# The last pair's causal attention in two halves: tokens 0 to 191 beside the gathers of its third tile, the rest behind them

## The chip, the cores and the metric

The kernel runs on one core of one Trainium2 chip. The metric is the device time of one execution in microseconds. The profile comes from one execution recorded by the hardware profiler.

## The reference

Thirty-two samples go through a two-level network of float32 layers. A tokenizer (four spectral convolutions of 64 x 64 images) gives 64 tokens a sample, and with 128 tokens of text each sample has 192 tokens of 64 features. Three residual layers follow (a recurrent step, a mixture of experts, an attention), and then a residual layer with a memory looked up by product keys. The last one is what the change is about:

```python
kv_scores, indices = _pk(x, Wq_pk, pk_keys)      # 16 entries per token and head, softmaxed
ind = indices + offsets[None, None, :, None]
k = jnp.einsum('bnhk,bnhkd->bnhd', kv_scores, keys_table[ind])
v = jnp.einsum('bnhk,bnhkd->bnhd', kv_scores, values_table[ind])
sim = jnp.einsum('bihd,bjhd->bhij', q, k)
sim = jnp.where(causal, sim, neg)
attn = jax.nn.softmax(sim, axis=-1)
out = jnp.einsum('bhij,bjhd->bhid', attn, v)
out = out.transpose(0, 2, 1, 3).reshape(b, n, HEADS * DIM)
return out @ Wo
```

Each token fetches 16 rows of 128 numbers (a key and a value) for each of 8 heads, weights and adds them, and then attends to itself and the earlier tokens of its own sample.

## The kernel before

Samples go in 16 pairs. A pair has 384 tokens, which are three tiles of 128 (NT3 = 3): tokens 0 to 191 are the first sample, 192 to 383 the second. Three pairs are in work at a time: the front of pair i+1 (layers and search for entries), the rows of pair i (gathers), the back of pair i-1 (causal attention).

**Rows.** One row is one tile and one head, so a pair has 24, numbered 0 to 23, and rows 0 to 15 belong to tiles 0 and 1. GpSimd (POOL) issues 16 indirect DMAs a row (`pool_gather`, L670) into a ring of four buffers, GATH, and runs through all pairs by itself: it waits for the indices of a tile and for the buffer (`gather_free`). ScalarE (ACT) multiplies the 16 slices by their weights (`a_consume`, L886), VectorE (DVE) adds them into KV (`v_consume`, L893) and so frees the buffer.

**Back.** `t_back`, `a_back` and `v_back` are its parts on TensorE (PE), ACT and DVE. Steps of it are: KV is turned by PE (L1274, six groups, "kv") and copied to KVT by ACT and DVE (L961); the queries are multiplied by PE (L1285) and copied (L1040 on ACT, L922 on DVE); values times output weights are made by PE (L1293, three groups, one a tile) and copied by ACT (L1045) into VW. Then come six blocks of 64 queries, nb = 0 to 5: three for the first sample with 64, 128 and 192 keys, and three for the second. A block has scores (`sims`, L1302, two halves), mask and maximum (L932, L935, DVE), exponentials (L1054, ACT), scaling by the sum (`v_scale5`, L955), turning (`turnp`, L1312 and L1313), a copy (`a_pt`, L1083), the products (`outs`, L1323) and the addition to the residual (`v_out5`, L949). The banks PB2 and PB3 of PSUM go round by counted semaphores: BACK lists who uses each bank in which order.

**Order.** No scheduler sets the order. Every engine has one instruction stream, and `weave` merges the sections of a round into it: each section yields marks, STEPS gives them durations, and chains that stand in one window are merged in proportion. Windows follow each other on every engine. An engine executes its stream strictly in this order, so a waiting instruction holds up all behind it. The last two calls in `rounds` are for the end: the round with i = 15 has a window with the first three steps of the back of pair 14, one with rows 0 to 10, one with the rest of the back of pair 14 beside rows 11 to 23, and `keep_x` (copies of what the back of pair 15 reads: XC and NT2, L900 and L901). Then comes the whole back of pair 15 alone.

## Time and profile before

| | us |
|---|---|
| median of 3 runs | 8628.49 |
| lowest, highest run | 8618.34, 8636.04 |
| profiled execution, its own time | 8612.81 |
| span of its trace | 8611.0 |
| POOL busy in the span | 5939.7 (69%) |

The page gives, for each engine, the time in which it executed, and then the chain of work that ended last: at each step what released it. On this page POOL has 60% of that chain and PE 13%. The rest of the reading is of the last 250 us, with the timeline of each engine (start, duration, instructions, and in brackets what the engine was idle for) and tables of busy time for stretches. Row n of pair 15 is recognised by ACT's group of 16 multiplications: row 23 is the last, and the rows are some 20 us apart.

### The profile page before, as it was taken

The numbers are of one execution on the slowest core, as the hardware profiler recorded it, in microseconds if no ns is written. First come the engines' busy times: TensorE is split into PE (matmuls) and PEld (weight loads), VectorE is DVE, ScalarE is ACT, GpSimd is POOL, SyncE is SP. The second block draws the span as 40 slices with busy tenths as digits, with TensorE's granted clock in tenths as the row PEclk, the third lists the DMA queues.
The fourth block names the chain that finished last, engine by engine and source line by source line (L and its number), as shares of the span: only waits on it lengthen the run. The fifth ranks groups of instructions, "written<-read, shape, count | busy, mean of one in ns | idle before, by whom it ended". The sixth has DMA issues, their size and how long they took to land.

```text
span 8611.0 us, 111801 instructions
## 1 busy us (share of the span) xinstructions
PE 6113.0 (71%) x30064; PEld 4613.3 (54%) x30064; DVE 4933.1 (57%) x16123; ACT 3291.5 (38%) x9885; POOL 5939.7 (69%) x6159
## 2 busy tenths in 40 slices
PE   6868979787877879787887879687887865242104
PEld 5547756666565646666565646566565643121103
DVE  1246484848575674847575674847566573736422
ACT  1213334444434344444443444344443443333222
POOL 0007667777777777777777777777777777777774
PEclk7766666666666666566656666566666665555555
DMA  1102222222222222222222222222222222121111
GB/s 30 17 7 68 52 52 59 60 59 60 63 60 61 60 57 61 60 60 60 63 60 60 60 58 61 58 62 60 63 60 58 59 58 53 51 54 51 53 53 32
DMA packets 660625, 471.63 MB, mean 55 GB/s; under 512 B 560624, under 2 KB 561008, under 8 KB 659632
## 3 DMA queue, kind: packets, MB, share of 16 engines
q0 software_dynamic: 196608, 403.05, 17.7%
q1 hardware_dynamic: 463344, 60.87, 4.5%
q8 instruction: 268, 4.39, 0.2%
q14 instruction: 405, 3.32, 0.1%
...
## 4 chain that ended last, share of the span: by engine, by line
POOL 60%; issue 20%; PE 13%; DVE 4%; SPq 1%; DVEq 1%; ACT 1%; DMA 1%; POOLq 0%; ACTq 0%
POOL GATH L670 60%; PE MM L457 3%; PE MM L472 1%; DVE KV L893 1%; PE PB L1205 1%; PE PB L1193 1%; PE MM L493 1%; PE MM L496 1%; PE MM L409 1%; PE TP L466 1%; PE PB L1141 1%; PE PB L1213 0%; PE PB L1172 0%; PE MM L432 0%; SPq L625 0%
## 5 line engine op out<-in xcount | busy, mean ns | idle before, releaser
L670 POOL DMA_INDIRECT GATH<-in_table,IDX x6144 | 5933.5, 966 | 2579.3 <-issue 2491.8
L886 ACT ACTIVATE GATH<-GATH,WT 128x128 f32<-128x128 f32 x6144 | 1883.3, 390 | 1961.1 <-DMA GATH<-in_table,IDX 1960.2
L893 DVE TENSOR_REDUCE KV<-GATH 128x128 f32<-128x2048 f32 x384 | 1392.8, 3627 | 1223.3 <-ACT GATH L886 1215.6
L457 PE MATMUL MM<-SPEC,SW 128*128 128x8 f32 (+1 forms) x8800 | 1153.5, 288 | 101.8 <-DMA SW<-in_sw 70.2
L457 PEld LDWEIGHTS MM<-SPEC,SW 128*128 128x128 f32 (+1 forms) x8800 | 1146.3, 248 | 139.4 <-issue 137.1
L566 DVE COPY TURN<-TP 80x512 f32<-80x512 f32 (+1 forms) x512 | 345.3, 684 | 451.1 <-PE TP L489 277.5
L1323 PE MATMUL PB<-AREA 128*64 128x64 f32 (+1 forms) x2304 | 317.5, 298 | 361.6 <-ACT AREA L1083 361.4
L409 PE MATMUL MM<-F,TURN 128*128 128x80 f32 x2048 | 367.2, 339 | 195.2 <-DVE TURN L566 191.3
L1323 PEld LDWEIGHTS PB<-AREA 128*64 128x64 f32 (+1 forms) x2304 | 255.3, 192 | 443.0 <-issue 395.0
L409 PEld LDWEIGHTS MM<-F,TURN 128*128 128x128 f32 x2048 | 337.8, 250 | 247.6 <-issue 186.8
L525 ACT ACTIVATE U<-MM 128x320 f32<-128x320 f32 (+1 forms) x416 | 218.7, 526 | 644.3 <-PE MM L409 390.9
L496 PEld LDWEIGHTS MM<-G,TURN 80*128 80x128 f32 x2048 | 315.0, 222 | 242.9 <-issue 125.2
L570 DVE COPY TURN<-TP 128x512 f32<-128x512 f32 (+1 forms) x320 | 216.9, 682 | 359.4 <-PE TP L466 212.2
L496 PE MATMUL MM<-G,TURN 80*128 80x128 f32 x2048 | 320.3, 307 | 69.0 <-DVE TURN L566 69.0
L493 PE MATMUL MM<-IMG,CONV 128*128 128x512 f32 x512 | 326.6, 725 | 29.0 <-ACT IMG L525 29.0
L472 PE MATMUL MM<-G,TURN 40*128 40x128 f32 x1280 | 300.4, 408 | 62.9 <-DVE TURN L570 62.7
L525 ACT ACTIVATE IMG<-MM,CONV 128x512 f32<-128x512 f32 x256 | 174.8, 684 | 434.8 <-PE MM L496 433.2
L472 PEld LDWEIGHTS MM<-G,TURN 40*128 40x128 f32 x1280 | 269.3, 304 | 111.1 <-issue 89.2
L1141 PE MATMUL PB<-NTR,W1E 104*128 104x384 f32 x512 | 279.6, 684 | 36.8 <-ACT AREA L984 36.8
L525 ACT ACTIVATE SPEC<-MM 128x160 f32<-128x160 f32 x320 | 95.1, 297 | 547.4 <-PE MM L457 308.0
L1205 PE MATMUL PB<-KT,AREA 64*128 64x192 f32 x768 | 260.2, 513 | 50.9 <-ACT AREA L1007 38.2
L869 DVE TENSOR_REDUCE PF<-SEARCH 128x16 f32<-128x800 f32 (+1 forms) x288 | 268.0, 931 | 30.7 <-issue 8.1
...
## 6 DMA issues: line engine op xcount, KB each, us to landing
...
CONV<-in_cwb SPq DMA_DIRECT2D x128, 4.0 KB
CONV<-in_cwb SPq DMA_DIRECT2D x128, 0.1 KB
...
```

The costliest lines, as they stand in the source:

```text
L409: m = e.matmul(p[:, 80 * j:80 * j + 80], TURN[:, c % 2, 128 * j:128 * j + 128], F1[:, :], start=True, stop=True)
L457: m = e.matmul(pv[r, :, k, :], SW[r, half, k % HM, w:w + WID * beside], Sv[r, :, c * MODES + k, :], start=True, stop=True)
L472: m = e.matmul(p[:, 128 * a:128 * a + 128], TURN[0:40, i % 2, 128 * a:128 * a + 128], G3[:, :], start=True, stop=True)
L493: e.matmul(p[:, :], CONV[:, 0:128], IMG[:, q, 512 * c:512 * c + 512], start=True, stop=False, skip_group_check=True)
L496: m = e.matmul(p[:, 128 * j:128 * j + 128], TURN[0:80, (CHUNKS + c) % 2, 128 * j:128 * j + 128], G4[:, :], start=False, stop=True, skip_gr ...
L525: e.activation(dst, MM[n % 2][src] if not callable(src) else src(MM[n % 2]), func, **kw).then_inc(mm_out, 1)
L670: e.indirect_dma_start(GATH[:, r, k, :], None, table, bass.IndirectOffsetOnAxis(IDX[:, u // H, u % H, k:k + 1], 0)).then_inc(gath[r], 16)
L886: m = e.activation(GATH[:, r, k, :], GATH[:, r, k, :], ACT.Copy, scale=WT[:, u // H, u % H, k:k + 1])
L893: e.tensor_reduce(KV[:, u // H, :, u % H, :], GATH[:, u % RING, :, :].rearrange("p k (c d) -> p c d k", c=2), AX.X, ALU.add).then_inc(S["g ...
L1141: e.matmul(PB[2 + n % 2][:, 0:TOK], W1[:, 128 * n:128 * n + 128], NTR[:, :], start=True, stop=True).then_inc(full["front", 2 + n % 2], 1)
L1205: m = e.matmul(PB[2 + n % 2][:, SEQ * a:SEQ * a + SEQ], QT[:, b, r, 2 * c:2 * c + 2, :], KT[:, SEQ * b:SEQ * b + SEQ], start=True, stop=True)
L1323: m = e.matmul(o, PT[0:p0 + hi - lo, slot(c, p0), 64 * h:64 * h + 64], VW[0:p0 + hi - lo, t, h, :], start=(h == 0 and c == 0), stop=(h == ...
```

## The change

The back of the last pair gets a plan of its own, "last" (LAST for the banks, STEPS, and `t_last`, `a_last`, `v_last`, `sp_last`), and `last_round` takes the place of both final calls. Its windows are: the first three steps of the back of pair 14; the rest of it beside rows 0 to 12; `keep_x`; rows 13 to 15; steps 0 to 11 of "last" beside rows 16 to 20; rows 21 to 23; steps 12 and on of "last". Steps 0 to 11 do tiles 0 and 1: four of the six groups that turn KV, all queries, two of the three groups of VW, and the blocks nb = 0 to 2 up to their results. Steps 12 and on turn the last two groups of KV (which hold tile 2), make the third group of VW, and do the blocks nb = 3 to 5. A second count of `weighted` tells PE when tile 2 is there. Nothing is computed twice or left out, and the rounds before the last are as they were.

```diff
+LAST = [("kvA", 2, 2), ("kvB", 3, 2), ("q5A", 2, 2), ("q5B", 3, 2), ("vwA", 2, 2), ("s5A", 2, 3), ("s5B", 3, 3),
+        ("kvC", 2, 1), ("kvD", 3, 1), ("vwC", 2, 1), ("s5C", 2, 3), ("s5D", 3, 3), ("pt0", 0, 6), ("out", 1, 6)]
...
+LATE = 12
+
+
+def last_round():
+
+
+    return [[[("back", 0, BACK_IN)]],
+            [[("back", BACK_IN, len(STEPS["back"]))], whole("hold") + [("rows", 0, 13)]],
+            [whole("keep_x")],
+            [[("rows", 13, 2 * H)]],
+            [[("last", 0, LATE)], [("rows", 2 * H, 2 * H + 5)]],
+            [[("rows", 2 * H + 5, NT3 * H)]],
+            [[("last", LATE, len(STEPS["last"]))]]]
...
 
+        def sp_last(e, i):
+            yield 18.2
+            e.wait_ge(*event("out_sb", i, 1))
+            e.dma_start(out[bass.ds(i * TOK, TOK), :].rearrange("(t p) d -> p t d", p=128), OUTB[:, :, :]).then_inc(S["stored"], 16)
...
 
-        def v_out5(e, i, nb):
-            e.wait_ge(*filled("back", i, "out", nb))
+        def v_last(e, i):
+            yield 0
+            e.drain().then_inc(S["weighted"], 1)
+            for n in range(2):
+                yield n + 0.5
+                e.wait_ge(*filled("last", i, "kvB", n))
+                kvt_out(e, 2 * n + 1).then_inc(empt["back", 3], 1)
+            e.wait_ge(*filled("last", i, "kvA", 1))
+            for n in range(2):
+                yield 3.5 + 2 * n
+                e.wait_ge(*filled("last", i, "q5B", n))
+                for s in range(2):
+                    ins = e.tensor_scalar(Q5[:, 2 * n + 1, :, s, :], PB[3][:, 0:TOK].rearrange("p (n q) -> p n q", n=6), PICK[:, s:s + 1], None, ALU.mult)
+                ins.then_inc(empt["back", 3], 1)
+            for b in range(2):
+                if b:
+                    yield LATE
+                    e.drain().then_inc(S["weighted"], 1)
+                    yield LATE + 0.5
+                    e.wait_ge(*filled("last", i, "kvD", 0))
+                    kvt_out(e, 5).then_inc(empt["back", 3], 1)
+                at0 = LATE + 2 if b else 8
+                for n in range(6 * b, 6 * b + 6):
+                    yield at0 + 0.4 + n // 2 % 3
+                    nb, ib, half = n // 2, n // 2 % 3, n % 2
+                    name = ("s5A", "s5B")[half]
+                    jn = 64 * (ib + 1)
+                    s = PB[bank("back", name)][:, 0:384].rearrange("p (a t) -> p a t", t=SEQ)
+                    e.wait_ge(*filled("last", i, *late(name, nb, 3)))
+                    fence(e)
+                    e.copy_predicated(s[:, :, jn - 64:jn], LATER[:, :].rearrange("p (o c) -> p o c", o=1).to_broadcast([128, 2, D]),
+                                      NEG[:, 0:1].rearrange("p (a b) -> p a b", b=1).to_broadcast([128, 2, D])); e.drain()
+                    sl = nb % 2
+                    e.tensor_reduce(NM5[:, sl, 2 * half:2 * half + 2], s[:, :, 0:jn], AX.X, ALU.max, negate=True).then_inc(S["maxed5"], 1)
+                    if half == 0 and ib > 0: v_scale5(e, i, nb - 1, "last")
+                    if half == 0 and ib > 1: v_out5(e, i, nb - 2, "last")
+                yield at0 + 3.3
+                v_scale5(e, i, 3 * b + 2, "last")
+                v_out5(e, i, 3 * b + 1, "last")
+                yield at0 + (3.9 if b == 0 else 4)
+                v_out5(e, i, 3 * b + 2, "last")
+            e.drain().then_inc(S["out_sb"], 1)
...
+        def a_last(e, i):
+            for n in range(2):
+                yield n + 0.5
+                e.wait_ge(*filled("last", i, "kvA", n))
+                kvt_out(e, 2 * n).then_inc(empt["back", 2], 1)
+            for n in range(2):
+                yield 3.3 + 2 * n
+                e.wait_ge(*filled("last", i, "q5A", n))
+                for s in range(2):
+                    ins = e.activation(Q5[:, 2 * n, :, s, :], PB[2][:, 0:TOK].rearrange("p (n q) -> p n q", n=6), ACT.Copy, scale=PICK[:, s:s + 1])
+                ins.then_inc(empt["back", 2], 1)
+            def vw_out(t):
+                e.wait_ge(*filled("last", i, *late("vwA", t, 2)))
+                e.activation(VW[:, t, :, :].rearrange("p h d -> p (h d)"), PB[2][:, :], ACT.Copy).then_inc(empt["back", 2], 1)
+            for t in range(2):
+                yield 6.5 + t
+                vw_out(t)
+            for b in range(2):
+                if b:
+                    yield LATE + 0.5
+                    e.wait_ge(*filled("last", i, "kvC", 0))
+                    kvt_out(e, 4).then_inc(empt["back", 2], 1)
+                    yield LATE + 1.5
+                    vw_out(2)
+                at0 = LATE + 2 if b else 8
+                for n in range(6 * b, 6 * b + 6):
+                    yield at0 + 0.6 + n // 2 % 3
+                    half, nb = n % 2, n // 2
+                    jn = 64 * (nb % 3 + 1)
+                    if half == 0 and nb >= 2: e.wait_ge(*emptied("last", i, "pt0", nb - 2))
+                    e.wait_ge(*event("maxed5", i, n + 1))
+                    for a in range(2):
+                        hp = 2 * half + a
+                        ins = e.activation(P5[:, nb % 2, hp, 0:jn], PB[2 + half][:, SEQ * a:SEQ * a + jn], ACT.Exp, bias=NM5[:, nb % 2, hp:hp + 1], accum_out=DEN5[:, nb % 2, hp:hp + 1])
+                    ins.then_inc(empt["back", 2 + half], 1)
+                    if half == 1 and nb % 3 >= 1:
+                        yield at0 + 0.8 + nb % 3
+                        a_pt(e, i, nb - 1, "last")
+                yield at0 + 3.6
+                a_pt(e, i, 3 * b + 2, "last")
...
-                e.wait_ge(*emptied("back", i, "pt0", nb))
-                if nb == 0: e.wait_ge(*emptied("back", i, "vwA", 2))
+                e.wait_ge(*emptied(kind, i, "pt0", nb))
+                if kind == "last" and nb in (0, 3): e.wait_ge(*emptied(kind, i, *(("vwC", 0) if nb else ("vwA", 1))))
+                elif nb == 0: e.wait_ge(*emptied(kind, i, "vwA", 2))
...
-
+            return kv, vw, sims, turnp, outs
+
+        def t_last(e, i):
+            kv, vw, sims, turnp, outs = t_back_parts(e, i, "last")
+            yield 0
+            e.wait_ge(*event("weighted", i, 1))
+            for n in range(4):
+                yield n // 2
+                kv(n)
+            for n in range(4):
+                yield 2 + n
+                name = ("q5A", "q5B")[n % 2]
+                e.wait_ge(*free("last", i, name, n // 2))
+                fence(e)
+                e.matmul(PB[2 + n % 2][:, 0:TOK], WQ5[:, 128 * n:128 * n + 128], NTC[:, :], start=True, stop=True).then_inc(full["back", 2 + n % 2], 1)
+            yield 6
+            e.wait_ge(*emptied("last", i, "kvA", 1)); e.wait_ge(*emptied("last", i, "kvB", 1))
+            for t in range(2):
+                yield 6 + t
+                vw(t)
+            e.wait_ge(*emptied("last", i, "q5A", 1)); e.wait_ge(*emptied("last", i, "q5B", 1))
+            for b in range(2):
+                if b:
+                    yield LATE
+                    e.wait_ge(*event("weighted", i, 2))
+                    kv(4); kv(5)
+                    yield LATE + 1
+                    e.wait_ge(*emptied("last", i, "kvC", 0)); e.wait_ge(*emptied("last", i, "kvD", 0))
+                    vw(2)
+                at0 = LATE + 2 if b else 8
+                yield at0
+                sims(6 * b); sims(6 * b + 1)
+                for ib in range(3):
+                    nb = 3 * b + ib
+                    yield at0 + 0.5 + ib
+                    if ib < 2: sims(2 * nb + 2); sims(2 * nb + 3)
+                    yield at0 + 0.7 + ib
+                    turnp(nb)
...
                 run(a_round(layers=False), i, GROUPS, None)
-            run(a_round(layers=False, front=False), PAIRS - 1, None, None)
-            run([[whole("back")]], PAIRS, None, None)
```

On ACT, around row 20 of pair 15 (GATH<-GATH,WT are the row's multiplications, L1083 or L1198 is `a_pt`, L1054 or L1169 an exponential). Before:

```order
L886 ACTIVATE GATH<-GATH,WT 128x128 [waits kept_wt,gathered0]
L886 ACTIVATE GATH<-GATH,WT 128x128 x7
L1054 ACTIVATE AREA1,DEN5<-PB2,NM5 128x128 [waits maxed5,back_out0]
L1054 ACTIVATE AREA1,DEN5<-PB2,NM5 128x128
L1054 ACTIVATE AREA1,DEN5<-PB3,NM5 128x128 [waits maxed5]
L1054 ACTIVATE AREA1,DEN5<-PB3,NM5 128x128
L886 ACTIVATE GATH<-GATH,WT 128x128 x8
L1083 ACTIVATE AREA4<-PB0 64x512 [waits back_full0]
```

With the change:

```order
L916 ACTIVATE GATH<-GATH,WT 128x128 x4
L1198 ACTIVATE AREA4<-PB0 64x512 [waits back_full0]
L916 ACTIVATE GATH<-GATH,WT 128x128 [waits kept_wt,gathered0]
L916 ACTIVATE GATH<-GATH,WT 128x128 x3
L1169 ACTIVATE AREA1,DEN5<-PB2,NM5 128x192 [waits maxed5,back_out0]
L1169 ACTIVATE AREA1,DEN5<-PB2,NM5 128x192
L1169 ACTIVATE AREA1,DEN5<-PB3,NM5 128x192 [waits maxed5]
L1169 ACTIVATE AREA1,DEN5<-PB3,NM5 128x192
L916 ACTIVATE GATH<-GATH,WT 128x128 x4
L1198 ACTIVATE AREA4<-PB0 128x512 [waits back_full0]
L916 ACTIVATE GATH<-GATH,WT 128x128 x8
L1198 ACTIVATE AREA4<-PB0 128x512 [waits back_full0]
```

Before, this row stands beside block nb = 4 of pair 14; now it holds the exponentials of nb = 2 of pair 15 and the copies of its blocks 1 and 2.

On DVE, the end of the back of pair 14 before (L955 scales block 5, L949 adds, L893 reduces rows 21 to 23, L900 and L901 are `keep_x`):

```order
L954 RECIPROCAL DEN5<-DEN5 128x4 [waits back_out3,back_out2]
L955 TENSOR_TENSOR AREA1<-AREA1,DEN5 128x768
L949 TENSOR_TENSOR OUTB<-XC,PB1 64x64 [waits back_full1]
L893 TENSOR_REDUCE KV<-GATH 128x2x64 [waits multiplied]
L949 TENSOR_TENSOR OUTB<-XC,PB1 64x64 [waits back_full1]
L893 TENSOR_REDUCE KV<-GATH 128x2x64 [waits multiplied]
L900 COPY XC<-XK 128x192
L901 COPY NT2<-NT2 64x384
```

With the change, the end of the first half of pair 15 (L1029 scales block 2) and what stands behind it:

```order
L1028 RECIPROCAL DEN5<-DEN5 128x4 [waits back_out3,back_out2]
L1029 TENSOR_TENSOR AREA1<-AREA1,DEN5 128x768
L1022 TENSOR_TENSOR OUTB<-XC,PB1 64x64 [waits back_full1]
L923 TENSOR_REDUCE KV<-GATH 128x2x64 [waits multiplied]
L1022 TENSOR_TENSOR OUTB<-XC,PB1 64x64 [waits back_full1]
L923 TENSOR_REDUCE KV<-GATH 128x2x64 [waits multiplied] x3
L1035 COPY KVT<-PB3 128x4x128 [waits back_full3]
L1005 COPY_PREDICATED PB2<-LATER,NEG 128x2x64 [waits back_full2]
```

The copies of `keep_x` stood behind row 23 and stand behind row 12 now; behind row 23 comes the one copy of KVT that needs tile 2.

On PE, from the last products of pair 14 into the back of pair 15, before:

```order
L1323 MATMUL PB1<-AREA3,AREA4 64x64 [waits back_out0]
L1323 MATMUL PB1<-AREA3,AREA4 64x64 x15
L1274 MATMUL PB2<-IDB,KV 128x128 [waits weighted,back_out2]
L1274 MATMUL PB2<-IDB,KV 128x128 x3
L1274 MATMUL PB3<-IDB,KV 128x128 [waits back_out3]
L1274 MATMUL PB3<-IDB,KV 128x128 x3
L1274 MATMUL PB2<-IDB,KV 128x128 [waits back_out2]
L1274 MATMUL PB2<-IDB,KV 128x128 x3
L1274 MATMUL PB3<-IDB,KV 128x128 [waits back_out3]
L1274 MATMUL PB3<-IDB,KV 128x128 x3
L1274 MATMUL PB2<-IDB,KV 128x128 [waits back_out2]
L1274 MATMUL PB2<-IDB,KV 128x128 x3
```

With the change, from the last products of nb = 2 of pair 15 into its second half:

```order
L1423 MATMUL PB1<-AREA3,AREA4 64x64 [waits back_out0]
L1423 MATMUL PB1<-AREA3,AREA4 64x64 x15
L1386 MATMUL PB2<-IDB,KV 128x128 [waits weighted,back_out2]
L1386 MATMUL PB2<-IDB,KV 128x128 x3
L1386 MATMUL PB3<-IDB,KV 128x128 [waits back_out3]
L1386 MATMUL PB3<-IDB,KV 128x128 x3
L1392 MATMUL PB2<-WO5,KVT 128x128 [waits back_out2,back_out3]
L1392 MATMUL PB2<-WO5,KVT 128x128 x3
L1401 MATMUL PB2<-KVT,AREA2 128x64 [waits back_out2]
L1401 MATMUL PB2<-KVT,AREA2 128x64
```

Before, six groups of transposes follow, then queries, three groups of VW and six blocks. With the change two groups of transposes and one of VW stand before the scores of nb = 3.

## Rows read from the trace of the kernel before

**Rows 1.** Stretches: span, busy time (and instructions) of each engine, clock, DMA.
```profile
8300.00:8400.00 100.00, 17.05 (x72) 14.36 (x72) 24.71 (x24) 29.61 (x103) 75.62 (x81) 0.50 0.20 53
8529.00:8611.00 82.00, 58.58 (x296) 45.88 (x296) 20.41 (x52) 20.35 (x67) 0.00 (x0) 0.62 0.01 2
```

**Rows 2.** Timeline of POOL, gathers of pair 15: start us, us, instruction, idle before.
```profile
8411.05 1.67 POOL L670 DMA_INDIRECT GATH<-in_table,IDX  x1 [0.30 <-issue]
...
8489.18 1.60 POOL L670 DMA_INDIRECT GATH<-in_table,IDX  x1 [0.31 <-issue]
...
8518.55 0.94 POOL L670 DMA_INDIRECT GATH<-in_table,IDX  x1 [0.30 <-issue]
```

**Rows 3.** Timeline of DVE, from row 15 of pair 15 to its back.
```profile
8364.66 3.58 DVE L893 TENSOR_REDUCE KV<-GATH 128x128 f32<-128x2048 f32 x1 [15.08 <-ACT GATH L886]
...
8391.52 0.69 DVE L955 TENSOR_TENSOR AREA<-AREA,DEN 128x512 f32<-128x512 f32 x1
...
8410.94 0.96 DVE L955 TENSOR_TENSOR AREA<-AREA,DEN 128x768 f32<-128x768 f32 x1
...
8446.29 3.61 DVE L893 TENSOR_REDUCE KV<-GATH 128x128 f32<-128x2048 f32 x1 [17.31 <-ACT GATH L886]
...
8525.90 3.58 DVE L893 TENSOR_REDUCE KV<-GATH 128x128 f32<-128x2048 f32 x1 [14.78 <-ACT GATH L886]
...
8529.84 0.36 DVE L901 COPY NT<-NT 64x384 f32<-64x384 f32 x1
8532.40 0.69 DVE L961 COPY KVT<-PB 128x512 f32<-128x512 f32 x1 [2.20 <-PE PB L1274]
```

**Rows 4.** Timeline of ACT: rows 17, 21 and 23, then a copy of queries.
```profile
8399.92 4.78 ACT L886 ACTIVATE GATH<-GATH,WT 128x128 f32<-128x128 f32 x16 [13.37 <-DMA GATH<-in_table,IDX]
...
8480.43 4.78 ACT L886 ACTIVATE GATH<-GATH,WT 128x128 f32<-128x128 f32 x16 [13.18 <-DMA GATH<-in_table,IDX]
...
8521.09 4.78 ACT L886 ACTIVATE GATH<-GATH,WT 128x128 f32<-128x128 f32 x16 [14.03 <-DMA GATH<-in_table,IDX]
...
8538.59 1.05 ACT L1040 ACTIVATE AREA<-PB,PICK 128x384 f32<-128x384 f32 x2 [1.06 <-PE PB L1285]
```

**Rows 5.** Timeline of PE, back of pair 15.
```profile
8530.42 5.13 PE L1274 MATMUL PB<-IDB,KV 128*128 128x128 f32 x24 [19.57 <-DVEq L911]
...
8539.90 1.54 PE L1293 MATMUL PB<-WO,KVT 128*128 128x128 f32 x8 [0.31 <-ACT AREA L1040]
...
8545.04 2.05 PE L1293 MATMUL PB<-WO,KVT 128*128 128x128 f32 x8 [0.78 <-ACT AREA L1045]
8547.98 1.94 PE L1302 MATMUL PB<-KVT,AREA 128*128 128x64 f32 x8 [0.89 <-ACT AREA L1045]
...
8553.76 1.03 PE L1313 MATMUL PB<-IDB,AREA 128*64 128x128 f32 x4 [0.89 <-DVE AREA L955]
...
8557.70 2.93 PE L1302 MATMUL PB<-KVT,AREA 128*128 128x192 f32 x8
...
8572.67 6.50 PE L1323 MATMUL PB<-AREA 128*64 128x64 f32 x32 [1.25 <-ACT AREA L1083]
...
8582.29 1.94 PE L1312 MATMUL PB<-IDB,AREA 128*64 128x128 f32 x8 [1.12 <-DVE OUTB L949]
...
8586.87 2.23 PE L1302 MATMUL PB<-KVT,AREA 128*128 128x192 f32 x8
8590.96 1.06 PE L1312 MATMUL PB<-IDB,AREA 128*64 128x128 f32 x8 [1.86 <-DVE OUTB L949]
...
8594.03 5.89 PE L1323 MATMUL PB<-AREA 128*64 128x64 f32 x32 [1.45 <-ACT AREA L1083]
```

**Rows 6.** A stretch of the back of pair 15; PEclk is the column behind POOL.
```profile
8535.00:8540.00 5.00, 4.17 (x13) 1.63 (x14) 2.21 (x4) 2.52 (x5) 0.00 (x0) 1.00 0.00 0
```

**Rows 7.** Timeline of SP's DMA queue, the end.
```profile
8608.78 0.38 SPq L658 DMA_DIRECT2D out<-OUTB  x1
```

120 lines of the change are left out of this document (68 added, 52 removed).

## The prediction, made before the change was run

> **What bounds the kernel now.** I read the table of stretches and then the timeline of each engine, all of them at the end of the span, because the change touches nothing before the last round. First the table of stretches [rows 1]: beside the rows of pair 15 POOL is busy 75.6 of 100 us, and in the last 82 us not at all. Then the timeline of POOL [rows 2]: each indirect DMA is followed by the next after 0.30 us, which makes 1.25 us a gather and 20 us a row of 16, and the bracket says that the 0.30 us wait for nothing. So up to the last gather at 8518.55 the end is set by POOL alone. ACT and DVE are idle 13 us and more before each row [rows 3, 4]: they wait for data, they don't make it late. After the last gather the chain is ACT's multiplication of row 23 (8521.09), DVE's sum (8525.90 to 8529.48), and then the whole back of pair 15, alone, to the store [rows 3, 4, 5, 7]. PE works 58.58 of these 82 us [rows 1], but no engine is saturated: each step waits for the step before. This serial tail of 81.5 us (8529.48 to 8611.0) is what the change cuts, and since POOL needs nothing of it, half of it has free room beside the gathers.
>
> **What is moved off the end.** Steps 0 to 11 need tiles 0 and 1 only, rows 0 to 15, and DVE has these at 8364.66 + 3.58 = 8368.2 [rows 3]. What is left behind row 23 I build from rows of the old tail, as a new chain from 8529.48:
> 1. To PE's first transposes. Before they came at 8530.42, of which two copies of `keep_x` are the part up to 8530.20 (8529.84 + 0.36) and the hand-over 0.22. The copies now stand behind row 12. Start: 8529.48 + 0.22 = 8529.70.
> 2. Two groups of KV instead of six. The first two groups of before are the same two steps: from 8530.42 to the end of DVE's copy at 8532.40 + 0.69 = 8533.09, which is 2.67 us [rows 3, 5]. Now 8532.37.
> 3. Hand-over to the one group of VW: 0.26 us, as from ACT's copy (8538.59 + 1.05) to PE at 8539.90 [rows 4, 5]. Now 8532.63.
> 4. One group of VW, its copy and the hand-over to the scores: 8547.98 - 8545.04 = 2.94 us [rows 5]. Now 8535.57. All four query products and two groups of VW are gone from here.
> 5. Scores of nb = 3 and 4, mask, exponentials, scaling, up to the turning of nb = 3. In the old tail this took 16.7 us, because the products of nb = 1 and 2 lay between, 6.50 us for the latter [rows 5]. The new order has nothing between, as in the first block of the old tail: 8553.76 - 8547.98 = 5.78 us. The shapes are those of nb = 0 and 1, and nb = 3 and 4 have the same. Now 8541.35.
> 6. From the turning of nb = 3 to the end nothing changes in the order: 8582.29 to 8611.0, 28.71 us [rows 5, 7]. Now 8570.06.
> The span thus loses 40.94 us. That is half of the tail, since blocks of both samples are alike.
>
> **What is added beside the gathers.** Its cover is this. Alone, the first half took from 8530.42 to 8572.67 + 6.50 = 8579.17, or 48.8 us, with two score groups of nb = 3 among it [rows 5]. Now it lies between 8368.2 and the moment at which ACT has to take row 21, 8480.43 [rows 4], which leaves 112 us; it is spread over rows 16 to 20, in five periods of 20 us. In the order of ACT the last pieces stand within and behind row 20: four multiplications, exponentials of nb = 2, four more, a copy, eight more, a copy. None of their waits depends on a later row: PE and DVE can finish what ACT waits for with the rows up to 20. I estimate the end of the products of nb = 2 from the landing of row 20 at 8460.4 (one period before 8480.43): 4.78 us of multiplications, some 4 us of exponentials and copies, two turnings and one product at 1.9 us each, and 6.50 us, together 21 us if nothing overlaps, about 8481. Only DVE's last addition is behind that, and it stands ahead of the sum of row 21, which isn't due before 8485. So the rows aren't held: cost 0. Without this cover it would be the 31 us and more worked out below.
>
> The back of pair 14 moves from rows 11 to 23 to rows 0 to 12. It has 13 rows as before, POOL issues there at the same pace, and its three first steps are where they were; SP's store of pair 14 goes out earlier, in a queue with nothing else in it. Cost 0.
>
> **The port between DVE and POOL** is the one price that I see. Two gathers of the last 110 us took 1.67 and 1.60 us instead of 0.94 [rows 2], and the first began 0.11 us after the start of a scaling over 768 elements, at 8410.94 [rows 2, 3]. A scaling over 512 elements at 8391.52 had no such effect [rows 3]: no gather began in it. The change puts three more scalings beside the gathers (256, 512 and 768 elements) and two copies. Bounds: 0, and the length of all of them, which is at most 0.69 x 2 + 0.96 for the scalings and 8530.20 - 8529.48 = 0.72 for the copies, 3.1 us; below zero nothing is possible, as POOL has no stalls to lose. I take 0.4 us, about one hit of 0.7 in two chances. The Trainium skill (page "SBUF — State Buffer", section "SBUF: two separate sides") says that DVE operations in a two-port mode, or with two SBUF inputs against a reading GpSimd, lock the port that GpSimd also needs, and that descriptors written by GpSimd wait for it. It speaks against moving work beside gathers, and by it the sum would be up to 2.7 us worse; the 1.67 us row agrees with a lock, the gathers beside the 512-element scaling show that not every operation is paid.
>
> **The sum.** 40.94 - 0.4 = 40.5 us off a profiled time of 8612.81, so 8572.3 for such an execution. The profiled execution lies 15.7 us below the median of the three runs, which spread over 17.7 us; I take the difference off the median: 8628.5 - 40.5 = 8588.0 us, 0.47% faster.
>
> **Rivals.**
> (a) TensorE's clock. In the old tail it was granted 1.00, 2.4 GHz, in 8535 to 8540 [rows 6], after PE had become busy at 8530.42 behind 19.57 us idle; other parts ran at 0.50, 1.2 GHz. Item 6 contains fast pieces: 2.23 us for scores over 192 keys against 2.93, 1.06 for turning against 1.94, 5.89 for products against 6.50 [rows 5]. The shorter tail has the same gaps but at other moments. If it never gets the high clock, add 0.70 + 0.88 + 0.61 = 2.2 us, with their like 3 us: 8591. If it has more of it, about 3 us less. This lies in my range.
> (b) The rows are held. If the first half were stretched by waits, ACT would reach row 21 late. Rows 21 and 22 land 40.7 and 20.6 us before row 23, and need 4.78 us each, so a delay up to 40.7 - 9.6 = 31 us past 8480 is caught up; from there each us counts. For it: PE, ACT and DVE change hands some thirty times in five rows, more than twice as densely as in the back of pair 14. Against it: the 21 us above. With a delay of 50 us the gain would be 21 us: 8607.
> (c) The change doesn't do what it says: a wait for tile 2 stands in the first half (a bank shared with a late step, a count too high), so it runs behind row 23 too. The orders show the only wait for `weighted` in its second count behind the products of nb = 2. It would leave 8628.
> (d) Slower than before: the ring. Row 23 may only be gathered when row 19 has been summed. That was at 8446.29 + 3.61 = 8449.90 [rows 3], and row 23's first gather was issued at 8518.55 - 15 x 1.25 = 8499.8 [rows 2], so there are 50 us of slack. DVE's sum of row 19 now stands behind mask and scaling of nb = 1, which wait for PE. Held by more than 50 us POOL would stop, above 50 + 40.5 = 90 us the kernel would lose, and at 108 us it would be slower by 0.2%: 8646. Since even the whole first half takes 48.8 us alone, I give it little.
>
> **Chances and range.** The forecast with the spread of the clock (a) 0.88, rows held 0.06, no effect 0.04, the ring 0.02. The range: clock and port give -3 to +6 us about 8588, and the median of a few runs can lie 9 us to either side, as the three shown do; together 8575 to 8604. Rival (b) begins at its upper end. A measurement of this kernel tells about 0.2%, 17 us, from no change. The gain is 2.3 times that, so faster 0.92; some of (b) and all of (c) fall within it, 0.06; slower 0.02.
>
> **What would show it.** Right: the last gather is issued at about 8519, row 23 is multiplied about 2.5 us after it, and from the end of its sum to the end of the span there are 40.6 us instead of 81.5; two groups of L1274's transposes, one of VW, no queries and three blocks behind it; products of nb = 2 finished at about 8481; POOL's idle time 0.30 us throughout. Step 5 is wrong if PE's turning of nb = 3 comes over 13 us after its transposes. Rival (b) would show as ACT's row 21 to 23 starting late behind their DMAs, (d) as a gather that waits for DVE's sum, (a) as PEclk 0.50 from 8530 on. The forecast is wrong if the last row is processed later than 8526, or if the runs drift by more than the three of before.

## The result, and the profile after

The changed kernel takes 8589.24 us (median of six runs, 8583.50 to 8591.69) beside 8631.33 us for the kernel before (six runs, 8618.34 to 8640.72). The ratio is 0.995, 95% interval 0.994 to 0.9961. Forecast were 8588.0 us in a range of 8575 to 8604 and a gain of 40.5 us. The medians differ by 42.1 us.

The profiled executions seem to say less: the span fell from 8611.0 to 8585.5, by 25.5 us. POOL's first gather shows why the two spans must not be compared as wholes. The columns here and in the fences behind are start, us, engine, line, operation, buffers, count, and in brackets the idle time before with its releaser. The first fence is of after, the second of before:

```profile
643.73 1.09 POOL L700 DMA_INDIRECT GATH<-in_table,IDX  x1 [636.96 <-issue]
...
8067.16 0.26 DVE L930 COPY XC<-XK 128x192 f32<-128x192 f32 x1 [0.17 <-issue]
```

```profile
631.65 1.09 POOL L670 DMA_INDIRECT GATH<-in_table,IDX  x1 [624.89 <-issue]
...
8051.41 0.26 DVE L900 COPY XC<-XK 128x192 f32<-128x192 f32 x1 [0.17 <-issue]
```

The same code took 12.1 us longer up to the first gather, and at the start of the last round after was 15.8 us late (8067.16 against 8051.41; I take the copy `XC<-XK` of that round's start as the mark, DVE in both). From that mark on two executions can be laid side by side. Up to the end of row 23's sum it took 478.07 us before and 478.09 after; from there to the end of the span 81.52 and 40.25. So the whole gain, 41.3 us, lies in the tail, where it was forecast. (That the stretch before it agrees to 0.02 us is in part chance: two differences of 0.8 us cancel in it, see the port below.)

The stretches of the changed kernel (100 us beside pair 15's rows, then the tail; columns are busy us and number of instructions of each engine, then PEclk, DMA share and GB/s) against [rows 1]:

```profile
8320.00:8420.00 100.00, 8.25 (x23) 5.19 (x24) 20.89 (x11) 24.83 (x82) 75.61 (x81) 0.50 0.20 53
8545.00:8585.50 40.50, 28.09 (x152) 23.29 (x152) 8.62 (x23) 9.00 (x31) 0.00 (x0) 0.61 0.01 3
```

PE's busy time in the tail fell from 58.58 to 28.09 us. POOL beside the rows is at 75.61 of 100, as before. Now each engine from the time at which the first half meets the rows to the end. POOL, against [rows 2], with the two gathers that DVE lengthened and the last one of the kernel:

```profile
8446.17 1.10 POOL L700 DMA_INDIRECT GATH<-in_table,IDX  x1 [0.30 <-issue]
...
8480.09 1.32 POOL L700 DMA_INDIRECT GATH<-in_table,IDX  x1 [0.30 <-issue]
...
8534.24 0.95 POOL L700 DMA_INDIRECT GATH<-in_table,IDX  x1 [0.30 <-issue]
```

DVE, against [rows 3]:

```profile
8446.03 0.43 DVE L1029 TENSOR_TENSOR AREA<-AREA,DEN 128x256 f32<-128x256 f32 x1
...
8479.64 0.96 DVE L1029 TENSOR_TENSOR AREA<-AREA,DEN 128x768 f32<-128x768 f32 x1
...
8483.31 3.63 DVE L923 TENSOR_REDUCE KV<-GATH 128x128 f32<-128x2048 f32 x1
8493.26 0.21 DVE L1022 TENSOR_TENSOR OUTB<-XC,PB 64x64 f32<-64x64 f32 x1 [6.32 <-PE PB L1423]
8501.56 3.58 DVE L923 TENSOR_REDUCE KV<-GATH 128x128 f32<-128x2048 f32 x1 [8.08 <-ACT GATH L916]
...
8541.67 3.58 DVE L923 TENSOR_REDUCE KV<-GATH 128x128 f32<-128x2048 f32 x1 [16.52 <-ACT GATH L916]
8547.42 0.69 DVE L1035 COPY KVT<-PB 128x512 f32<-128x512 f32 x1 [2.17 <-PE PB L1386]
```

ACT, against [rows 4]:

```profile
8476.41 1.27 ACT L916 ACTIVATE GATH<-GATH,WT 128x128 f32<-128x128 f32 x4 [13.43 <-DMA GATH<-in_table,IDX]
8477.59 0.40 ACT L1169 ACTIVATE AREA<-PB,NM 128x192 f32<-128x192 f32 x1
...
8485.51 1.07 ACT L1198 ACTIVATE AREA<-PB 128x512 f32<-128x512 f32 x2 [2.24 <-PE PB L1412]
8496.75 4.78 ACT L916 ACTIVATE GATH<-GATH,WT 128x128 f32<-128x128 f32 x16 [10.16 <-DMA GATH<-in_table,IDX]
...
8536.86 4.78 ACT L916 ACTIVATE GATH<-GATH,WT 128x128 f32<-128x128 f32 x16 [15.32 <-DMA GATH<-in_table,IDX]
```

PE and the store on SP's queue, against [rows 5, 7]:

```profile
8486.73 6.50 PE L1423 MATMUL PB<-AREA 128*64 128x64 f32 x32 [1.25 <-ACT AREA L1198]
8545.44 1.94 PE L1386 MATMUL PB<-IDB,KV 128*128 128x128 f32 x8 [52.22 <-DVEq L992]
8548.21 2.05 PE L1392 MATMUL PB<-WO,KVT 128*128 128x128 f32 x8 [0.83 <-DVE KVT L1035]
8551.04 1.94 PE L1401 MATMUL PB<-KVT,AREA 128*128 128x64 f32 x8 [0.78 <-ACT AREA L1149]
...
8556.89 1.94 PE L1411 MATMUL PB<-IDB,AREA 128*64 128x128 f32 x8 [0.89 <-DVE AREA L1029]
...
8565.49 1.06 PE L1411 MATMUL PB<-IDB,AREA 128*64 128x128 f32 x8 [1.86 <-DVE OUTB L1022]
...
8568.56 5.91 PE L1423 MATMUL PB<-AREA 128*64 128x64 f32 x32 [1.46 <-ACT AREA L1198]
...
8579.35 3.64 PE L1423 MATMUL PB<-AREA 128*64 128x64 f32 x32 [1.38 <-ACT AREA L1198]
```

```profile
8583.33 0.38 SPq L684 DMA_DIRECT2D out<-OUTB  x1
```

Read from top to bottom: row 20 lands, and ACT takes its first four multiplications at 8476.41, then the exponentials of nb = 2 at 8477.59. PE's products of nb = 2 run from 8486.73 to 8493.23 and DVE adds them at 8493.26. Row 21 is taken at 8496.75 directly behind its DMA, so nothing holds it. PE then stands idle for 52.22 us until 8545.44, 0.19 us behind the sum of row 23 (8541.67 + 3.58 = 8545.25). The last gather (8534.24) is followed by ACT's row 23 after 2.62 us; before, these were 2.54 us. From there on the chain is two groups of transposes, one of VW and three blocks.

### The profile page after: what moved, and what is told of

The parts are those of the page before. It is cut to its first block, busy times and chain, and to the rows that moved or that the text cites. A ratio compares the mean times of both kernels' runs of the same rounds, so it can differ in the third digit from the quotient of the medians.

```text
span 8585.5 us, 111803 instructions
## 1 busy us (share of the span) xinstructions
PE 6138.6 (71%) x30064; PEld 4636.8 (54%) x30064; DVE 4933.7 (57%) x16123; ACT 3293.3 (38%) x9885; POOL 5943.7 (69%) x6159
## 4 chain that ended last, share of the span: by engine, by line
POOL 59%; issue 20%; PE 14%; DVE 4%; SPq 1%; DVEq 1%; ACT 1%; DMA 1%; POOLq 0%; ACTq 0%
POOL GATH L700 59%; PE MM L477 3%; PE MM L492 1%; DVE KV L923 1%; PE PB L1320 1%; PE PB L1308 1%; PE PB L1256 1%; PE PB L1287 1%; PE MM L429 1%; PE MM L513 1%; PE MM L516 1%; PE PB L1328 1%; PE MM L452 1%; PE TP L486 1%; SPq L371 0%
## 5 line engine op out<-in xcount | busy, mean ns | idle before, releaser
L1386 PE MATMUL PB<-IDB,KV 128*128 128x128 f32 x384 | 82.9, 388 | 297.3 <-DVEq L941 153.5
```

## The experiments

All comparisons of places are made between the last round's start, the end of row 23's sum and the end of the span. The following table has them for every profiled execution, in us; "landing" is ACT's first multiplication of row 23.

| kernel | first gather | round start | start to last sum | last sum to end | landing to end | start to end |
|---|---|---|---|---|---|---|
| before | 631.65 | 8051.41 | 478.07 | 81.52 | 89.91 | 559.59 |
| before_again | 631.58 | 8048.44 | 478.08 | 80.98 | 89.37 | 559.06 |
| move_only | 632.50 | 8061.92 | 477.46 | 83.82 | 92.21 | 561.28 |
| after | 643.73 | 8067.16 | 478.09 | 40.25 | 48.64 | 518.34 |
| after_again | 632.79 | 8060.85 | 477.96 | 39.39 | 47.78 | 517.35 |
| after_third | 633.28 | 8067.45 | 478.01 | 42.24 | 50.63 | 520.25 |
| beside_19_23 | 632.55 | 8060.22 | 479.04 | 45.84 | 56.35 | 524.88 |
| beside_21_23 | 632.16 | 8058.56 | 480.28 | 51.86 | 63.83 | 532.14 |
| warm_pe | 632.11 | 8049.30 | 477.32 | 37.78 | 46.28 | 515.10 |
| four_early | 630.38 | 8057.25 | 476.80 | 31.75 | 40.14 | 508.55 |
| four_early_b | 634.01 | 8056.27 | 476.68 | 34.65 | 43.04 | 511.33 |
| four_early_warm | 634.22 | 8070.39 | 477.59 | 33.82 | 42.29 | 511.41 |
| port | 631.12 | 8069.77 | 483.49 | 42.24 | 50.64 | 525.73 |

**The changed kernel and the old one again.** No edit. after_again and after_third are the changed kernel, before_again is the old one.

> The changed kernel again, unaltered, for a second trace and runs beside those of the others. In its first trace the sum of row 23 ended at 8545.25 and the span at 8585.5, a tail of 40.3 us, while the first gather of all began 12 us later than in the trace of before (643.7 against 631.7). Theory: the tail is 40.3 us again to 0.3 us, and the start differs by some us from run to run, so the median is 8589 and the gain over the kernel before 40 to 42 us. Rival: the later start belongs to the changed kernel, then the first gather begins at 643 to 644 again, and the tail's gain is 12 us more than the time shows.

> The changed kernel once more, beside the two better ones. Theory: 0.995 of the kernel before again, tail 39.4 to 40.3 us. Rival: the ratio depends on the chip or the session by more than 0.1%, then it leaves 0.994 to 0.996.

> The kernel before, unaltered, for a second trace. Measured from the copy of XC that opens the last round, the first trace had the last sum end after 478.1 us and the span after 559.6 us; the tail was 81.5 us. Theory: 478 and 560 to 562 us again, while the first gather and the start of the round move by up to 15 us from run to run. Rival (the last round itself varies as much as the whole): over 3 us away from 478, then the gain measured in that stretch is no better known than the total.

after_again: 8579.73 us (five runs, 8571.97 to 8584.11), ratio 0.9955 [0.9942, 0.9969]. after_third: 8585.62 (five runs), 0.9956 [0.9942, 0.9969]. before_again: one run, 8609.3. The first gather was at 632.79 and 633.28 in the repeats of after, 631.58 in that of before: the 643.73 of the first trace was that execution's and not the change's. It isn't all of the spread: from the first gather to the round start passed 7417 to 7439 us, in code that is the same in all of them (7419.8 and 7416.9 in before, 7423.4, 7428.1 and 7434.2 in after).

A part of this is not chance. Over the gathers that nothing lengthens, some 5,700 in each trace, one begins on average 1.2484 us behind the one before it in both traces of before, and 1.2505 to 1.2508 us in all three of after, in move_only, port and four_early_warm; warm_pe, both kernels "beside" and both traces of four_early are at 1.2483 or 1.2484. The pace thus goes with the program and not with the execution. The difference of 0.0022 us is worth some 12 us over the 5,350 such gathers in the middle of the kernel (an estimate, the one times the other), and the edits touch nothing there. The pace is not the whole of it either, as four_early and the two "beside" took 7422 to 7428 us at the short pace. Why a program has the one or the other wasn't tried. It means that a difference of whole times below some 10 us can't be put down to an edit of the last round.

Of the expectations, the tail of "40.3 us again to 0.3 us" came as 39.39 and the median of 8589 as 8579.73, with a gain of 36.3 us and not 40 to 42; the third trace's tail left its 39.4 to 40.3 us upwards, at 42.24, while its ratio stayed in the stated bounds; and before_again ended 559.06 us behind the mark, a little less than the 560 to 562 expected. The tail is 39.4 to 42.2 us in three traces of one kernel. Why it varies at all shows in TensorE's rows of after_again, to be held against the same steps of after above:

```profile
8559.19 1.94 PE L1411 MATMUL PB<-IDB,AREA 128*64 128x128 f32 x8 [1.23 <-DVE OUTB L1022]
...
8563.50 5.23 PE L1423 MATMUL PB<-AREA 128*64 128x64 f32 x32 [1.38 <-ACT AREA L1198]
...
8573.61 2.05 PE L1423 MATMUL PB<-AREA 128*64 128x64 f32 x32 [1.38 <-ACT AREA L1198]
```

Turning of nb = 4 takes 1.94 us where after had 1.06, its products 5.23 instead of 5.91, the last products 2.05 instead of 3.64. The number of instructions is the same; where the high clock falls differs: in after it was granted 0.84 on the mean of 8560 to 8570 and 0.50 in 8570 to 8580, in after_again 0.67 and 0.84. In after_third these three steps took 1.94, 6.50 and 3.64 us, and its tail is the longest.

**The move without the division.** The back of pair 14 and the copies move as in the change, pair 15's back stays whole behind row 23:

```diff
             [whole("keep_x")],
-            [[("rows", 13, 2 * H)]],
-            [[("last", 0, LATE)], [("rows", 2 * H, 2 * H + 5)]],
-            [[("rows", 2 * H + 5, NT3 * H)]],
-            [[("last", LATE, len(STEPS["last"]))]]]
+            [[("rows", 13, NT3 * H)]]]
...
             run(last_round(), PAIRS - 1, None, None)
+            run([[whole("back")]], PAIRS, None, None)
```

> Only the moving: the back of pair 14 beside rows 0 to 12 and the copies of keep_x behind row 12, but the back of pair 15 whole and undivided behind row 23, as in the kernel before. Theory (the gain is the division alone): the tail behind the last sum is 81.5 - 0.7 = 80.8 us, the time 8630, the same as before within 5 us. Rival (the moving itself gives or costs something, by the gathers or the ring): the last gather comes earlier or later by several us against the first gather of pair 15, and the time leaves 8622 to 8638.

8615.01 us (ten runs), ratio 0.9998 [0.9989, 1.0008]. Start to end is 561.28 us, beside 559.06 and 559.59 before. So the move costs nothing that can be seen up to the last sum (477.46), and gives nothing. Its tail was expected at 80.8 us, since the two copies no longer stand in it, and took 83.82, 2.3 to 2.8 us more than in before. Against the expectation it is 3.0 us more, of which 1.35 lie behind the last instruction: from SP's issue of the store to the end it took 3.57 us (8619.63 to 8623.2), where it is 2.17 to 2.24 in the other twelve traces. Another 1.4 is TensorE slower in the first 13 us (the last two query products took 1.62 us instead of 0.88, the first VW 2.08 instead of 1.54). The gain of the change is that of the division.

**How much cover the first half needs.** The first half beside rows 19 to 23, then beside rows 21 to 23 alone:

```diff
-            [[("rows", 13, 2 * H)]],
-            [[("last", 0, LATE)], [("rows", 2 * H, 2 * H + 5)]],
-            [[("rows", 2 * H + 5, NT3 * H)]],
+            [[("rows", 13, 19)]],
+            [[("last", 0, LATE)], [("rows", 19, 24)]],
```

(beside_21_23 has 21 in both places.)

> The same two halves, but the first lies beside rows 19 to 23 instead of 16 to 20, so nothing separates it from the last row. Theory: what the trace of the changed kernel shows about its last shared row (landing 8476.41, its sum 2.1 us late, products of nb = 2 finished at 8493.23, 16.8 us after the landing) now happens to row 23: PE can begin the second half only 16.8 us after the landing instead of 8.6 us, so the end is 8 us later than in the changed kernel, 8597. Rival (a) the rows are held much more, POOL stops or rows queue up: 8610 or more. Rival (b) the distance is not needed: 8589.

> The first half lies beside rows 21 to 23, the last three. Alone it took 48.8 us, and from the landing of row 21 to that of row 23 there are 40 us. In the variant beside rows 19 to 23 the end came 56.4 us behind the landing of row 23, in the kernel with the change 47.8 and 48.6 us. Theory (only what is left behind the landing of row 23 counts): the products of nb = 2 end 20 to 28 us behind this landing, and the span 59 to 67 us behind it. Rival (no cover at all, the waits of ACT and DVE on each row stretch the half beyond its 48.8 us and hold the rows): over 80 us, as in the kernel before (89.9 us).

TensorE around the end of the first half, in beside_19_23 and then in beside_21_23. L1422 are products, L1385 the transposes that begin the second half:

```profile
8539.06 6.50 PE L1422 MATMUL PB<-AREA 128*64 128x64 f32 x32 [1.25 <-ACT AREA L1197]
8546.00 1.94 PE L1385 MATMUL PB<-IDB,KV 128*128 128x128 f32 x8 [0.44 <-DVEq L991]
```

```profile
8543.66 6.50 PE L1422 MATMUL PB<-AREA 128*64 128x64 f32 x32 [1.25 <-ACT AREA L1197]
8550.60 1.94 PE L1385 MATMUL PB<-IDB,KV 128*128 128x128 f32 x8 [0.44 <-DVEq L991]
```

In both, products of nb = 2 end far behind the landing of row 23 (8545.56, 8550.16), and the second half starts 0.44 us after them: now that wait ends last, not row 23's sum (8539.26 and 8538.84). From landing to end it is 56.35 us, 5.7 to 8.6 more than in the three traces of after, and 63.83, 13.2 to 16.0 more. The theory gets both. In beside_21_23 the last sum comes 11.97 us behind the landing instead of 8.39, because ACT and DVE do steps of the half in between. Row 23 itself lands no later than in after (468.3 us behind the mark, there 469.7), so the rows aren't held, and these 3.6 us are part of the 63.83, not on top of them. Yet the medians of beside_19_23 (8579.74, ratio 0.9956 [0.9941, 0.9971]) and of after_again in the same comparison (8579.73) are equal. By the whole time the second rival (the distance is not needed) would have won, and the 8597 us expected were missed by 17. Four and five runs, each 10 to 12 us wide, didn't show the 5.7 to 8.6 us that the trace shows; the two profiled executions differ by 6.9 us (8586.93 and 8580.02). beside_21_23 had one run, 8592.49.

**One block more beside the gathers.** `EARLY = 4` blocks instead of three, beside rows 16 to 21; two blocks are left for the tail. The rest of the edit replaces 3 by `EARLY` in counts and due times:

```diff
-LAST = [("kvA", 2, 2), ("kvB", 3, 2), ("q5A", 2, 2), ("q5B", 3, 2), ("vwA", 2, 2), ("s5A", 2, 3), ("s5B", 3, 3),
-        ("kvC", 2, 1), ("kvD", 3, 1), ("vwC", 2, 1), ("s5C", 2, 3), ("s5D", 3, 3), ("pt0", 0, 6), ("out", 1, 6)]
+EARLY = 4
+LAST = [("kvA", 2, 2), ("kvB", 3, 2), ("q5A", 2, 2), ("q5B", 3, 2), ("vwA", 2, 2), ("s5A", 2, EARLY), ("s5B", 3, EARLY),
+        ("kvC", 2, 1), ("kvD", 3, 1), ("vwC", 2, 1), ("s5C", 2, 6 - EARLY), ("s5D", 3, 6 - EARLY), ("pt0", 0, 6), ("out", 1, 6)]
...
-LATE = 12
+LATE = 9 + EARLY
...
-            [[("last", 0, LATE)], [("rows", 2 * H, 2 * H + 5)]],
-            [[("rows", 2 * H + 5, NT3 * H)]],
+            [[("last", 0, LATE)], [("rows", 2 * H, 2 * H + 6)]],
+            [[("rows", 2 * H + 6, NT3 * H)]],
```

> Block nb = 3 is moved into the first part too: its 64 queries and keys are tokens 192 to 255, which lie in tile 1, so it needs nothing of tile 2. The first part now lies beside rows 16 to 21. Theory (a chain without cover): from the trace of the changed kernel the scores that follow VW start 5.8 us before the turning, and from the turning of nb = 4 (8565.49) to the end there are 20.0 us, so the tail is 6.1 + 5.8 + 20.0 = 31.9 us instead of 40.3, the time 8581, 0.995 becomes 0.994. Rival (rows are held by four blocks in six rows): the multiplication of row 23 begins over 2.6 us after the last gather's end or POOL stops, and the gain over the changed kernel is under 4 us.

> The kernel with four blocks in the first part again, whose first median lay 12.8 us below the changed kernel's where the two tails differ by 7.6 to 8.5 us. Theory: the tail is 31.8 us again and the median 8 us below that of the changed kernel in this batch, the rest was spread of the start. Rival: there is more to it than the tail, and 12 us stand again.

Block nb = 3 belongs to the second sample. Its 64 query tokens and its keys are tokens 192 to 255, which are complete once rows 8 to 15 are, so it too needs only two tiles. TensorE in four_early:

```profile
8497.80 1.94 PE L1426 MATMUL PB<-AREA 128*64 128x64 f32 x16 [0.77 <-ACT AREA L1201]
8534.24 1.94 PE L1389 MATMUL PB<-IDB,KV 128*128 128x128 f32 x8 [34.51 <-DVEq L993]
...
8539.84 2.05 PE L1404 MATMUL PB<-KVT,AREA 128*128 128x128 f32 x8 [0.78 <-ACT AREA L1151]
8543.10 2.90 PE L1404 MATMUL PB<-KVT,AREA 128*128 128x192 f32 x8 [1.21 <-ACT AREA L1172]
```

The products of nb = 3 now end at 8499.74 and PE waits 34.51 us for the last sum. The rows aren't held: 476.80 and 476.68 us up to the last sum. The tail is 31.75 and 34.65 us; 31.9 was expected. Start to end is 508.55 and 511.33, so 6.0 to 11.7 us less than in the three traces of after. In total time it was 8566.97 (ratio 0.994 [0.9926, 0.9954]) beside 8579.73 for the changed kernel in one comparison, where no run of the one reaches the other (8569.13 at most, 8571.97 at least), and 8584.15 (0.9956 [0.9943, 0.997]) beside 8585.62 in the other, where 8 us were expected and 1.5 came. It is the best version in the stretch that the edit touches, and clearly faster than the kernel before; that it beats the changed kernel in total time isn't shown.

**TensorE's clock in the tail.** Forty-four transposes of the identity, whose result nobody reads, from the landing of row 23 on, in the time in which PE waits for the sum:

```diff
                 if b:
                     yield LATE
+                    e.wait_ge(gath[3], (i * (NT3 * H // RING) + 23 // RING + 1) * 16 * TOPK)
+                    for _ in range(44): e.transpose(MM[0][:, 0:128], ID[:, :], ID[:, :])
                     e.wait_ge(*event("weighted", i, 2))
```

four_early_warm has the same on top of four_early.

> The kernel with the change, with 44 transposes of the identity on PE, into a bank that nobody reads, between the landing of row 23 and the end of its sum. Theory (the tail is a chain of which PE has some half, and PE ran most of it at 0.50 of its clock): PE starts the second half at 1.00 and stays there while it is busy, so the first groups (transposes, VW, scores, turning) take some half of their 2 us each, the tail gets 2 to 4 us shorter, 36 to 38 us. Rival (the clock falls back soon, or each hand-over is set by ACT and DVE): the tail stays 39.4 to 40.3 us. If the transposes last longer than the 8.4 us they have, the second half starts up to 2 us later.

> Four blocks in the first part, and the 44 transposes of the identity on PE while row 23 is summed. Theory (the two gains add): the tail of 31.8 us loses the 1.6 to 2.5 us that the transposes took off the tail of 40, so 29.3 to 30.2 us, and the time is 10 us below the changed kernel's, 0.994 of the kernel before. Rival (the first trace of four early blocks had its clock high at another place, and early heating takes that away): 31.8 us.

TensorE in warm_pe, and its table of stretches (the column behind POOL's is the granted clock):

```profile
8518.15 7.76 PE L1451 MATMUL MM<-IDB 128*128 128x128 f32 x44 [43.46 <-DMA GATH<-in_table,IDX]
8526.82 1.06 PE L1386 MATMUL PB<-IDB,KV 128*128 128x128 f32 x8 [0.92 <-DVEq L992]
8528.71 1.13 PE L1392 MATMUL PB<-WO,KVT 128*128 128x128 f32 x8 [0.83 <-DVE KVT L1035]
...
8535.51 1.94 PE L1411 MATMUL PB<-IDB,AREA 128*64 128x128 f32 x8 [0.97 <-DVE AREA L1029]
```

```profile
8525.00:8530.00 5.00, 3.10 (x25) 2.49 (x23) 2.32 (x2) 0.72 (x2) 0.00 (x0) 1.00 0.00 0
8530.00:8535.00 5.00, 2.54 (x16) 2.10 (x16) 2.13 (x8) 1.89 (x10) 0.00 (x0) 0.90 0.00 0
8535.00:8540.00 5.00, 3.72 (x24) 3.35 (x24) 1.05 (x3) 2.08 (x9) 0.00 (x0) 0.50 0.00 0
```

The idea works for some steps. The transposes of KV take 1.06 instead of 1.94 us and VW 1.13 instead of 2.05. Granted was 1.00 (2.4 GHz) in 8525 to 8530 and 0.90 in the next 5 us, but from 8535 to 8545 it was 0.50 (1.2 GHz) again, though PE was never idle for more than 1.4 us in a piece. So PE did not stay at 1.00 "while it is busy", as the theory had it. The tail took 37.78 us, 1.6 to 4.5 less than the three of after and within the 36 to 38 expected. The total, 8573.9 us (four runs, ratio 0.9952 [0.9936, 0.9969]), can't be told from after's. In four_early_warm it gave less:

```profile
8539.53 6.74 PE L1454 MATMUL MM<-IDB 128*128 128x128 f32 x44 [25.99 <-DMA GATH<-in_table,IDX]
8548.17 1.06 PE L1389 MATMUL PB<-IDB,KV 128*128 128x128 f32 x8 [1.90 <-DVEq L993]
8550.07 2.05 PE L1395 MATMUL PB<-WO,KVT 128*128 128x128 f32 x8 [0.83 <-DVE KVT L1037]
```

Only the first group had the high clock; in the next, VW, it was gone (granted 0.99 in 8545 to 8550, 0.50 in the 15 us behind). Its tail, 33.82 us, lies between the two of four_early without warming (expected were 29.3 to 30.2, its rival said 31.8), and its total is 8583.58 us (five runs, 0.9953 [0.9939, 0.9966]). Keeping PE busy ahead of the tail raises the clock for a few us, and what is gained is of the size by which the tail varies without it. What makes it fall back is open.

**The port between DVE and POOL.** Added work whose result nobody reads, beside gathers in pair 15's round: 16 additions of two operands over 768 elements, 16 over 512, and 16 copies from SBUF to SBUF over 768:

```diff
             yield u + 0.6
+            if isinstance(i, int) and i == PAIRS - 1 and u in (14, 15):
+                for _ in range(16):
+                    if u == 14: e.tensor_tensor(SEARCH[:, 0:512], SEARCH[:, 0:512], SEARCH[:, 768:1280], ALU.add)
+                    else: e.tensor_copy(SEARCH[:, 0:768], SEARCH[:, 768:1536])
+                    e.drain()
...
                 e.drain()
+                if not front:
+                    for _ in range(16): e.tensor_tensor(SEARCH[:, 0:768], SEARCH[:, 0:768], SEARCH[:, 768:1536], ALU.add); e.drain()
```

> The kernel with the change, and on DVE three groups of 16 extra operations on scratch beside gathers of the last round: additions of two SBUF operands over 768 elements behind row 12 (the shape of the scaling that stood beside a gather of 1.67 us), the same over 512 elements behind row 13, and copies SBUF to SBUF over 768 elements behind row 14. Theory (a gather pays if its beginning falls within a long two-operand addition): with operations back to back, 12 or so gathers beside the first group last 1.3 to 1.9 us, some 7 us in all, and the last sum comes so much later; the second group costs the same per us. Rival (a), by the page of the Trainium skill on SBUF, all three groups lock POOL out: three groups cost alike, in all 15 us or more. Rival (b), only exactly such scalings of 0.96 us hurt and 512 elements don't: only the first group shows.

DVE's added groups, and of POOL one gather beside each of them:

```profile
8328.12 16.69 DVE L939 TENSOR_TENSOR SEARCH<-SEARCH 128x768 f32<-128x768 f32 x16
...
8349.12 9.12 DVE L924 TENSOR_TENSOR SEARCH<-SEARCH 128x512 f32<-128x512 f32 x12
...
8372.43 10.04 DVE L925 COPY SEARCH<-SEARCH 128x768 f32<-128x768 f32 x16
```

```profile
8331.45 1.59 POOL L700 DMA_INDIRECT GATH<-in_table,IDX  x1 [0.30 <-issue]
...
8352.46 1.23 POOL L700 DMA_INDIRECT GATH<-in_table,IDX  x1 [0.30 <-issue]
...
8372.79 1.00 POOL L700 DMA_INDIRECT GATH<-in_table,IDX  x1 [0.30 <-issue]
```

Of the gathers beside the additions over 768, five took 1.59 to 1.60 us, with one of 0.94 or 0.95 between two of them. Beside those over 512, six took 1.21 to 1.23 and one 1.09; beside the copies none took more than 1.00. The longer gathers sum up to 5 x 0.65 + 6 x 0.28 + 0.15 = 5.1 us; up to the last sum it took 483.49 us, 5.4 more than the 478.09 of after. So these stalls reach the end of the kernel one for one, since POOL sets it. The expectation had the kind right and the number wrong: 12 gathers and 7 us were expected beside the first group, 5 and 3.3 us came. Neither rival held, as the copies cost nothing and 512 elements did cost. The size of one is worked out under the port below. One run, 8597.34 us.

## Why the prediction was right, point by point

**Right: what bounds the kernel.** The rows hold at 20 us each through POOL, whose idle time is 0.30 us throughout, and the tail behind the last sum is serial. From the round's start to the last sum 476.7 to 478.1 us in before, after, move_only and four_early, whether none, half or two thirds of pair 15's blocks stand beside the rows, are the evidence for the first, the fall of the tail for the second.

**Right: the new tail, step by step.** Forecast was a tail of 81.52 - 40.94 = 40.6 us, measured 40.25. Its steps from the rows above:

| step | forecast us | after |
|---|---|---|
| sum's end to PE's transposes | 0.22 | 8545.44 - 8545.25 = 0.19 |
| two groups of KV, to the end of DVE's copy | 2.67 | 8547.42 + 0.69 - 8545.44 = 2.67 |
| hand-over to VW | 0.26 | 8548.21 - 8548.11 = 0.10 |
| VW to the scores of nb = 3 | 2.94 | 8551.04 - 8548.21 = 2.83 |
| scores to the turning of nb = 3 | 5.78 | 8556.89 - 8551.04 = 5.85 |
| from there to the end | 28.71 | 8585.5 - 8556.89 = 28.61 |

The step with the greatest risk in it was the fifth: in the old tail the scores and the turning of nb = 3 are 16.8 us apart (8565.48 to 8582.29; the prediction says 16.7), and it was the first block of the old order, not nb = 3 itself, that gave its length. Hand-overs in the table are off by 0.16 us at most. The hand-over to VW was shorter; the bracket of L1392 names DVE's copy as the releaser, where I had taken the row of a copy of ACT.

**Right: the rows aren't held (rival b).** Forecast was the end of nb = 2's products 21 us behind the landing of row 20; it was 8493.23 - 8476.41 = 16.8. The estimate put all 4.78 us of multiplications ahead; only four of sixteen (1.27 us) stand ahead of the exponentials, and the rest runs beside DVE's scaling and PE. The sum of row 20 was late by 8483.31 - (8476.41 + 4.78) = 2.1 us, which row 21 didn't feel. Rival (b)'s loss, rows that are held, shows in no run: even in beside_21_23 row 23 landed on time, and what that kernel lost is the end of the half itself.

**Right: it does what it says, and the ring doesn't hold (c, d).** PE's idle time of 52.22 us before 8545.44 is what no wait for tile 2 in the first half looks like. No gather of after in the stretch of the change shows an idle time other than 0.30 or 0.31 us. move_only adds that nothing else of the change brings time.

**The port: the price is right, the bound at zero is wrong.** The sum took 0.4 us. In after two gathers were hit beside the first half (8446.17 with 1.10 us, 8480.09 with 1.32), 0.16 + 0.38 = 0.54 us. The four hits of the two kernels follow one rule: each such gather began inside a scaling, and it was longer than 0.94 us by the rest of that scaling less 0.12 or 0.13. In before: 8410.94 + 0.96 - 8411.05 = 0.85 us of rest, 0.73 longer; in after: 8446.03 + 0.43 - 8446.17 = 0.29 and 0.16, 8479.64 + 0.96 - 8480.09 = 0.51 and 0.38. The repeats have the same two hits, 1.14 and 1.24, and 1.02 and 1.29 us. One gather of before shows a limit of the rule. POOL's and DVE's row:

```profile
8451.73 0.94 POOL L670 DMA_INDIRECT GATH<-in_table,IDX  x1 [0.30 <-issue]
```

```profile
8451.72 0.46 DVE L955 TENSOR_TENSOR AREA<-AREA,DEN 128x256 f32<-128x256 f32 x1
```

It began 0.01 us behind a scaling over 256 elements and wasn't longer at all; in its place the scaling took 0.46 us instead of 0.43. The same shows in after_again (8201.09, 0.95 us, beside a scaling over 768 elements that began 0.01 us earlier and took 0.99).

The prediction says "below zero nothing is possible, as POOL has no stalls to lose". Its own rows have two: the 1.67 and 1.60 us, 1.39 us in sum, belong to scalings of pair 14, which the change moves to rows 0 to 12. There they cost 0.03 us. So the port took 0.54 and gave 1.39, about 0.8 us in the change's favour. Start to last sum doesn't show it, because the slower pace of after's gathers (some 0.002 us each, 373 of them) takes about 0.8 back. My guess of one hit of 0.7 was a fair size from a rougher picture. By the Trainium skill ("SBUF — State Buffer", section "SBUF: two separate sides") an operation with two SBUF inputs holds the port against a GpSimd operation that reads SBUF, and an fp32 copy from SBUF to SBUF keeps GpSimd from writing descriptors. The experiment port agrees on the first: gathers beside it took up to 1.60 us. On the second it disagrees: beside sixteen such copies no gather took more than 1.00 us. The measurement decides here.

**Right within its bounds: the clock (rival a).** Forecast were 3 us to either side of 40.6. Three traces of one kernel lie at 39.39 to 42.24, four_early's two are 2.9 us apart as well. The old tail was granted 1.00 in 8535 to 8540 [rows 6]; nothing in the rows foretold where the new one would have it.

**The chosen size of the total.** The forecast was made as old median less 40.5 us, and it came within 1.2 us of the median measured. That closeness is partly luck: in the later comparisons the same kernel measured 8579.73 and 8585.62, beside 8616.03 and 8624.58 for the kernel before, which is a gain of 36.3 and 39.0 us. The stretch from round start to end puts it at 38.8 to 42.2 us (559.06 and 559.59 before, 517.35 to 520.25 in the three traces of after). The pace of the gathers, worth some 10 us over the whole kernel, was in no term of the sum. So the mechanism is worth about 40 us, and the last digit of the median is not evidence for more.
